# Graph aggregation with its bias in one product: both halves of the bias in 33 rows, and VectorE's wait moved to the last plain product

### What does this kernel compute?

```python
N, D = 2048, 512; edges = 32768
# 1. graph layer
h   = layernorm(x)
HW  = h @ W                                        # 512 x 512
out = segment_sum(edge_weight[:, None] * HW[dst], src, 2048) + bias
x   = x + relu(out)
# 2. mixture of experts on layernorm(x): 64 experts, top 2, hidden 256
scores = sigmoid(xf @ gate_w.T); top_scores, top_idx = top_k(scores, 2)
routed = sum over the two chosen experts e of gate * (silu(xf @ w1[e]) * (xf @ w3[e])) @ w2[e]
shared = (silu(xf @ sw1) * (xf @ sw3)) @ sw2
x   = x + shared + routed
```

### Which lines change?

The two bias tiles of one row become one tile of 33 rows, with the high half in row 0, the low half in row 32 and zeros between, and the row of ones becomes 33 rows with ones in rows 0 and 32. One product at the start of a block adds both halves. The product behind the quads is gone, and `agg_ready` with it: VectorE and the sync queue wait on `plain_used`, for the count that the block's last quad brings. The bias is loaded twice, and ScalarE clears both tiles before it fills them.

```diff
+LOW = 32
-        bias_hi = sb("bias_hi", [1, D], f32r)
-        bias_lo = sb("bias_lo", [1, D], f32r)
+        bias_r = sb("bias_r", [LOW + 1, D], f32r)
-        bias_f = hid[0:1, 1]
+        bias_f, bias_low = hid[0:1, 1], hid[LOW:LOW + 1, 1]
-        one_r = sb("one_r", [1, P], f32r)
+        one_r = sb("one_r", [LOW + 1, P], f32r)
...
-            sp.dma_start(bias_f, gnn_bias.rearrange("(a d) -> a d", a=1)).then_inc(w_in, 16)
+            for b in (bias_f, bias_low):
+                sp.dma_start(b, gnn_bias.rearrange("(a d) -> a d", a=1)).then_inc(w_in, 16)
...
-            sp.wait_ge(agg_ready, TILES)
+            sp.wait_ge(plain_used, 2 * (QUADS + TILES))
...
-                pe.matmul(psum[:, 0], one_r[:], bias_hi[:], start=True, stop=True)
+                pe.matmul(psum[:, 0], one_r[:], bias_r[:], start=True, stop=True)
                 with pe.Fori(first, last + 1) as q:
...
-                pe.matmul(psum[:, 0], one_r[:], bias_lo[:], start=False, stop=True, skip_group_check=True
-                          ).then_inc(agg_ready, 1)
...
-            nc.scalar.copy(one_r[:], ones_b[0:1, :]).then_inc(w_hi_done, 1)
-            act.wait_ge(w_in, 80)
-            nc.scalar.copy(bias_hi[:], bias_f).then_inc(w_hi_done, 1)
+            nc.scalar.copy(one_r[:], zeros[0:LOW + 1, 0:P]).then_inc(bias_clear, 1)
+            nc.scalar.copy(bias_r[:], zeros[0:LOW + 1, :]).then_inc(bias_clear, 1)
+            act.wait_ge(bias_clear, 2)
+            nc.scalar.copy(one_r[0:1, :], ones_b[0:1, :])
+            nc.scalar.copy(one_r[LOW:LOW + 1, :], ones_b[LOW:LOW + 1, :]).then_inc(w_hi_done, 1)
+            act.wait_ge(w_in, 96)
+            nc.scalar.copy(bias_r[0:1, :], bias_f)
+            nc.scalar.copy(bias_r[LOW:LOW + 1, :], bias_low).then_inc(w_hi_done, 1)
...
-            v.tensor_tensor(bias_lo[:], bias_f, bias_hi[:].bitcast(fp32), ALU.subtract)
+            v.tensor_tensor(bias_r[LOW:LOW + 1, :], bias_low, bias_r[LOW:LOW + 1, :].bitcast(fp32), ALU.subtract)
...
+                return last        # aggregate(b) of VectorE: the block's last quad
-            def boundary(b):
+            def boundary(b, last=None):
...
-                    v.wait_ge(agg_ready, b + 1)
+                    v.wait_ge(plain_used, 2 * last + 2 * b + 4)
```

More of the change, by code:

```diff
@@ L262, in build_program @@
         landed, freed = sem("landed"), sem("freed")
-        ghi_ready, split_ready, split_used, plain_used, agg_ready, x1_done = (
-            sem("ghi_ready"), sem("split_ready"), sem("split_used"), sem("plain_used"), sem("agg_ready"), sem("x1_done"))
+        ghi_ready, split_ready, split_used, plain_used, bias_clear, x1_done = (
+            sem("ghi_ready"), sem("split_ready"), sem("split_used"), sem("plain_used"), sem("bias_clear"), sem("x1_done"))
         xn2_ready, xn2_stored = sem("xn2_ready"), sem("xn2_stored")
@@ L589, in _ @@
             pe.matmul(psum[0:1, 2, 0:P], free_f[:], ident[:], start=True, stop=True).then_inc(free_t, 1)
-            pe.wait_ge(w_in, 80)
+            pe.wait_ge(w_in, 96)
             for k in range(KD):
@@ L1329, in _ @@
             v.wait_ge(nodes_ready, 1)
-            blocks(v, aggregate, boundary)
+            for b in range(DRAIN):
+                boundary(b, aggregate(b))
+            with v.Fori(DRAIN, TILES) as b:
+                boundary(b, aggregate(b))
             boundary(TILES)
```

### What does the profiler show before the change?

One profiled execution on the slowest core, in us unless ns is written; L12 is line 12 of the kernel. 1 busy time (PEld: TensorE's weight loads), 2 busy tenths in 40 slices (PEclk: granted clock), 3 DMA queues, 4 the chain that ended last, 5 costly groups with the idle time before them and its releaser, 6 DMA issues.

```text
span 1050.4 us, 18136 instructions
## 1 busy us (share of the span) xinstructions
PE 919.1 (88%) x3750; PEld 642.4 (61%) x3752; DVE 809.1 (77%) x1810; ACT 538.4 (51%) x936; POOL 641.8 (61%) x573
## 2 busy tenths in 40 slices
PE   5499999159999999999999996999999999999850
PEld 3366665025666666666666675777777777777630
DVE  7788889147877777777777856878888888888657
ACT  0287888032433333333333304777788777777630
POOL 3577777577776756666666762456655565555630
PEclk8799999688999999999999988999999999999985
DMA  9464111277776656565666362899999999987739
GB/s 351 113 169 121 31 31 32 74 200 214 206 207 184 196 145 178 171 174 175 174 178 175 102 251 86 298 318 321 336 336 339 327 339 348 319 328 243 274 115 391
DMA packets 86174, 225.11 MB, mean 214 GB/s; under 512 B 19743, under 2 KB 29983, under 8 KB 85634
## 3 DMA queue, kind: packets, MB, share of 16 engines
q1 hardware_dynamic: 45042, 131.62, 34.9%
q0 software_dynamic: 35328, 84.21, 27.4%
q10 hardware_dynamic: 5776, 8.98, 2.6%
HBM read 202.38 MB, written 39.12 MB: 230 GB/s over the span
## 4 chain that ended last, share of the span: by engine, by line
PE 50%; POOL 15%; DMA 12%; issue 8%; DVE 8%; ACT 5%; DVEq 0%; ACTq 0%; POOLq 0%; SPq 0%
PE psum L719 12%; POOL sort_dram L462 12%; DMA rows<-xn_dram,rec 8%; PE psum L296 8%; PE psum L298 8%; PE psum L297 7%; ACT sw_hi L900 4%; PE psum L715 4%; PE psum L716 3%; DVE sw_lo L1393 2%; POOL ys_dram L507 2%; PE psum L731 2%; POOL rows L483 1%; DVE acc L1459 1%; DVE acc L1454 1%
## 5 line engine op out<-in xcount | busy, mean ns | idle before, releaser
L483 POOL DMA_INDIRECT rows<-hw_dram,scan x256 | 261.8, 1023 | 128.8 <-issue 76.1
L867 ACT ACTIVATE gw_hi<-rows,scan x158 | 110.8, 720 | 265.5 <-PE psum L716 227.6
L296 PE MATMUL psum<-sw_hi,xt_hi 128*128 128x512 f32 x448 | 187.1, 418 | 3.8 <-DVE acc L1314 3.8
L298 PE MATMUL psum<-sw_lo,xt_hi 128*128 128x512 f32 x448 | 179.4, 400 | 0.0
L297 PE MATMUL psum<-sw_hi,xt_lo 128*128 128x512 f32 x448 | 179.2, 400 | 0.0
L719 PE MATMUL psum<-rows,row_w 128*128 x316 | 164.2, 602 | 0.0
L507 POOL DMA_INDIRECT ys_dram<-scratch,rec x56 | 84.5, 1509 | 129.9 <-ACT scratch L930 102.6
L462 POOL DMA_INDIRECT sort_dram<-rec,rows x112 | 125.6, 1121 | 56.5 <-issue 33.8
L1289 DVE SCALAR_TENSOR_TENSOR gw_lo<-rows,scan,gw_hi x158 | 118.3, 749 | 34.0 <-issue 17.3
L1393 DVE TENSOR_TENSOR sw_lo<-rows,sw_hi 128x2048 fp32r<-128x2048 f32 x48 | 110.1, 2293 | 38.4 <-ACT sw_hi L900 38.4
L715 PE MATMUL psum<-gw_hi,row_oh 128*128 x158 | 105.2, 666 | 11.9 <-DVE gw_lo L1289 11.9
(11 more groups left out here) (268 smaller groups left out, 1843.8 us busy)
## 6 DMA issues: line engine op xcount, KB each, us to landing
rows<-in_L_ffn_w_dram SPq DMA_DIRECT2D x144, 512.0 KB, 6.5
scan<-in_L_ffn_w_dram SPq DMA_DIRECT2D x48, 512.0 KB, 6.4
ys_dram<-zeros SPq DMA_DIRECT2D x4, 2048.0 KB, 11.0
rows<-ys_dram SPq DMA_DIRECT2D x12, 512.0 KB, 8.0
acc<-in_x_dram SPq DMA_DIRECT2D x1, 4096.0 KB, 13.6
hw_dram<-scratch ACTq DMA_DIRECT2D x16, 256.0 KB, 4.1
rows<-hw_dram,scan POOLq DMA_INDIRECT x256, 3.7
xn_dram<-scratch ACTq DMA_DIRECT2D x16, 256.0 KB
```

Source lines behind the costliest of these rows:

```text
L296: pe.matmul(o, a_hi, b_hi, start=first, stop=False)
L298: return pe.matmul(o, a_hi, b_lo, start=False, stop=last)
L483: pool.indirect_dma_start(ring[:, PAIR * j + r], None, hw_dram, bass.IndirectOffsetOnAxis(sdst[:, t:t + 1], 0)).then_inc(gathered[j], 16)
L867: nc.scalar.activation(g_hi[:, bass.ds(((q + b) % 2) * 2 + s, 1), :], ring[:, bass.ds((q % QUADS_RING) * QUAD + 2 * s, 1), :], ACT.Copy, s ...
```

### How fast was the old version?

| | |
|---|---|
| median of 3 runs | 1055.29 us |
| lowest, highest | 1052.83, 1057.33 us |
| profiled execution: its own time | 1052.15 us |
| its span in the profile | 1050.4 us |
| TensorE matmul (PE) busy | 919.1 us (88%) |
| VectorE (DVE) busy | 809.1 us (77%) |
| ScalarE (ACT) busy | 538.4 us (51%) |
| GpSimd (POOL) busy | 641.8 us (61%) |

### What was predicted before the run?

TensorE was taken to set the pace in the sixteen node blocks. Of 0.43 us a block, 6.9 us in all, it took 0.34, 5.4 us in all, as saved: 1049.9 us, range 1046.5 to 1053.8.

### What happened to the run time?

The kernel now needs 0.82% less time.

The changed kernel took 1044.58 us (median of 7 runs, 1041.81 to 1048.92). The ratio is 0.9918, with a 95% interval of 0.9892 to 0.9944: 0.8% faster, 8.3 us between the medians. The profiled execution took 1042.56 us, its span 1040.8 us, against 1050.4.

What follows compares the result with a forecast made beforehand.

Steps and rivals of the forecast that it cites:

- what bounds the stage: Node blocks, 205 to 609 us: TensorE sets the pace, busy 289.00 of 289.00 us from 320 us, DVE 230.09 us.
- the expert stage was to keep its length: After the blocks: the expert stage starts earlier by what was saved and keeps its length.
- TensorE's idle time ahead of 320 us: Stretch before 320 us: TensorE idles 18 us, almost all of it in block 0.
- the plain products follow each other: Node blocks: the chain of waits runs through the plain products of L719, one every 1.33 us.
- the value of the removed product: End of each block: the low-half bias product holds TensorE 0.43 us, 6.9 us over sixteen; 0.34 taken, 5.4 in all.
- leaving the loop would eat part of it: End of each block: the queue leaving the loop and passing a wait, hidden before, may cut 6.9 us to 3.7.
- VectorE's wait: DVE waited for the low-bias product in 4 of 16 blocks, 5.3 us; its earlier release matters in block 0.
- 33 rows as quick as one: Bias product at block start: 33 rows should last what one row does, having the same 512 columns.
- the copies free: Start, before 44.1 us: four small ScalarE copies and the second bias load go where ScalarE had idled 14.10 us.
- The strongest way to the other side: Leaving the loop exposes as much fetch time as the product took, later DMA phases shift unluckily: 1057 us; slower 0.05.

### Why was the prediction right in kind and too small in size?

**The main cause.** Each of the sixteen blocks lost one TensorE product of one row (the low half of the bias) that stood between products of 128 rows, on the engine that sets the pace. It had cost 0.61 us a block: the boundary between two blocks (from the last plain product of one to the bias product of the next) fell from 12.51 to 11.90 us, and the stage of the sixteen blocks from 403.08 to 393.70 us. Its 512 columns take 0.23 us; the rest went because its own weight load and the next one stood in the open beside products of 128 rows. With 128 rows in place of one, at the same place, it cost 0.23 us. Adding such a product to the changed kernel, of 448 columns and with nobody waiting for it, brought the boundary back to 12.49 us and the whole kernel to 1054.51 us, against 1053.92 for the kernel before.

**Right: what bounds the stage.** TensorE was said to set the pace from 320 to 609 us, full at full clock. It still does after the change (287.00 of 287.00 us), and the time saved there went through to the end: the expert stage was to keep its length, and what follows the blocks took 443.1 us against 442.1. Two readings were a little off, and nothing rests on them: TensorE's idle time ahead of 320 us is 115.00 - 97.81 = 17.2 us and not 18, and the plain products follow each other every 1.32 to 1.39 us.

**Wrong: the value of the removed product.** The forecast took the distance from its start to the next product's start, 0.43 us, as the time for which it holds TensorE, and counted on 0.34 us a block and 5.4 us in all. It measured 0.61 us a block. Sixteen times that is 9.8 us; from the forecast's base of 1055.29 us that alone gives 1045.5, below its range. The distance between two starts counts the product's 512 columns and one weight load, but not the time ahead of it. The product could not start earlier because its own load, 0.18 us, did not run under the plain products before it; after it, the 0.19 us load of the next 128-row product did not run under it. Two loads and the step of a 512-column product are 0.18 + 0.19 + 0.23 = 0.60 us. With 127 rows of zeros added to the same product at the same place it cost 0.23 us, its load began 0.59 us before the modelled end of the products ahead of it, and the kernel took 1047.54 us against 1053.92. This pair shows that the price goes with the rows, and that the loads move under other products when it falls. Why loads of few rows are not drawn under products of 128 rows is not shown.

The Trainium skill, "TensorE: Matmul & The Clock Gate", section "Step-by-step: what each phase is for", says that weight loads are pulled ahead of running matmuls "when (a) the row groups don't conflict, or (b) the LDWEIGHTS targets the background weight buffer". The traces here agree for loads between products of 128 rows and between two products of one row (0.11 us from load to load), and show no such pull between 1 or 33 rows and 128. The same page of the Trainium skill, section "LDWEIGHTS (loading the stationary operand)", says that the load's time follows its columns and not its rows. The traces agree on the load alone, 0.18 us for one row and 0.19 for 128.

**Wrong: that leaving the loop would eat part of it.** The step from 0.43 down to 0.34 us rested on a queue that needs time to leave the loop and pass a wait, which the product had hidden. After the change the load of the gate's first product starts 0.59 us before the modelled end of the plain products. The queue was there in time, and nothing was taken off.

**Right, but worth less than it seems: VectorE's wait.** It was forecast to matter in the first block only. The wait fell from 5.3 to 2.8 us in all, and with VectorE released just as early but a spare product on TensorE, the kernel took 1054.51 us and nothing was gained. At the end of the first block, where TensorE waits for VectorE, the boundary fell by only 0.27 us, from 7.57 to 7.30. The first three blocks together took 83.51 us before, 82.05 in the changed kernel and 81.51 with the spare product, in one profile each. The one with more work is the shorter, so these blocks scatter, and whether the earlier release gives something there is not shown.

**Right: 33 rows as quick as one, and the copies free.** From the bias product to the first split product it is 0.43 us with one row and with 33, and ScalarE idled 4.46 us right behind its new copies. But that 0.43 was not a floor: with the merged product widened by zeros to 128 rows it is 0.31, and the block 0.32 us shorter.

**The base.** The forecast stood on 1055.29 us, the median of three runs. Over seven it is 1052.87. So 1049.9 us missed 1044.58 by 5.3: 2.4 by the base, and 2.9 by the saving, 8.3 in place of 5.4. In 24 later runs the kernel before took 1053.92, so this split is good to about 1 us.

**The strongest way to the other side** was a slower kernel by exposed fetch time behind the loop. None showed.

### What carries over to other kernels?

On an engine that never idles, the price of an instruction need not be its distance to the next one: here it was 0.61 us against 0.43. Compare two far marks, such as the last big product before it and the first big one after it, and look whether the weight loads around it start under the product before. A product of one row among 128-row ones cost 0.61 us here, where its columns take 0.23. Padding it with zero rows gave 0.38 us a block, putting it beside another of one row 0.39, and merging the two 0.61.

### What was not expected of the hardware?

- A 512-column fp32r product between 128-row products cost 0.61 us with one row and 0.23 us with 128 rows of which 127 were zeros. More rows made it faster.
- Two products of one row in sequence overlap their loads (0.11 us from load to load); a product of 33 rows and one of 128 do not (0.43 us from load to load).
- Widening the merged product from 33 to 128 rows brought the kernel to 1039.80 us, ratio 0.9884 to the kernel before against 0.9918 for the change itself. The two intervals overlap; the 0.32 us a block between their traces is the firmer number.
